# Graph layer with residual norm: the last block of 1024 nodes handled in two pieces, from the squares on

### What does this kernel compute?

```python
N, E = 50000, 50000        # nodes; edges, sorted by dst; 64 features, 128 hidden
msg   = relu(x[src] + edge_attr) + 1e-7
m     = segment_max(msg, dst, N)               # 0 where a node has no edge
e     = exp(msg - m[dst])
alpha = e / segment_sum(e, dst, N)[dst]
agg   = segment_sum(alpha * msg, dst, N)
h     = (agg + x) @ W1.T + b1                  # N x 128
h     = relu(layer_norm(h) * g1 + be1)         # over the 128 features
y     = h @ W2.T + b2                          # N x 64
out   = layer_norm(x + y)                      # over the 64 features, no scale or shift
```

### What was edited?

For block 48 alone, every step from the squares on is issued twice, each time for 512 of the 1024 nodes: first the even k (half 0), then the odd k (half 1). The semaphores count one more for that block. The second piece of the last matmul goes to the bank `ot_ps`, which before held the transposed sums. The store of the block stays one transfer, behind both pieces. All other blocks are issued as before.

```diff
--- before.py
+++ after.py
@@ -359,6 +359,17 @@
 
             return table[bass.ds(j * NODES, NODES), :].rearrange("(p k) c -> p k c", k=K)
 
+        def pieces(s):
+
+
+            if s.known and s.j == NB - 1:
+                return [(i, slice(i, i + 1), slice(i, K, 2)) for i in range(2)]
+            return [(0, slice(0, 2), slice(0, K))]
+
+        def y_of(i):
+
+            return y_ps if i == 0 else ot_ps
+
         block = ctx.enter_context(nc.Block())
 
         full_tiles, rest = divmod(E, P)
@@ -470,7 +481,7 @@
                         sp.dma_start(x_in[:, s.slot, :, :], node_rows(x, s.j)).then_inc(x_here[s.slot], 16)
                 s = slot.step(-9)
                 if s:
-                    wait(sp, normed, s.j + 1)
+                    wait(sp, normed, s.j + (2 if s.known and s.j == NB - 1 else 1))
                     if s.known and s.j == NB - 1:
                         sp.dma_start(out[s.j * NODES:N, :].rearrange("(p k) c -> p k c", k=K),
                                      res[0:tail_nodes, s.slot % 4, :, :]).then_inc(out_stored[s.slot], 16)
@@ -848,36 +859,42 @@
                     v.tensor_tensor(o_sum[:, s.slot % 2], agg[:, s.slot % 4], x_in[:, s.slot], ALU.add).then_inc(o_summed, 1)
                 s = slot.step(-2)
                 if s:
-                    dve.wait_ge(hinv_made, s.j + 1)
-
                     wait(dve, y_made, s.j - 1)
-                    v.scalar_tensor_tensor(h_n[:, s.slot % 2], h_ps[:, s.slot % 2], b1_c[:, 0:1], inv[:, s.slot % 2],
-                                           ALU.add, ALU.mult).then_inc(h_scaled, 1)
+                    for i, h, _k in pieces(s):
+                        dve.wait_ge(hinv_made, s.j + 1 + i)
+
+                        v.scalar_tensor_tensor(h_n[:, s.slot % 2, h], h_ps[:, s.slot % 2, h], b1_c[:, 0:1], inv[:, s.slot % 2, h],
+                                               ALU.add, ALU.mult).then_inc(h_scaled, 1)
                 s = slot.step(-4)
                 if s:
-                    dve.wait_ge(z_squared, s.j + 1)
                     wait(dve, zlog_made, s.j - 1)
-                    v.tensor_reduce(z_var[:, s.slot % 2, :], z_sq[:, s.slot % 2], AX_X, ALU.add).then_inc(zvar_made, 1)
+                    for i, _h, k in pieces(s):
+                        dve.wait_ge(z_squared, s.j + 1 + i)
+                        v.tensor_reduce(z_var[:, s.slot % 2, k], z_sq[:, s.slot % 2, k], AX_X, ALU.add).then_inc(zvar_made, 1)
                 s = slot.step(-3)
                 if s:
-                    dve.wait_ge(y_made, s.j + 1)
-                    v.tensor_tensor(z[:, s.slot % 4], y_ps.rearrange("p (k c) -> p k c", k=K),
-                                    x_in[:, s.slot], ALU.add).then_inc(z_made, 1)
-                    dve.wait_ge(z_made, s.j + 1)
-                    v.tensor_reduce(z_sum[:, s.slot % 2, :], z[:, s.slot % 4], AX_X, ALU.add).then_inc(z_summed, 1)
-                    dve.wait_ge(z_summed, s.j + 1)
-                    v.scalar_tensor_tensor(z[:, s.slot % 4], z_sum[:, s.slot % 2, :].rearrange(
-                        "p (k a) -> p k a", a=1).broadcast_to((P, K, C)), -1.0 / C, z[:, s.slot % 4],
-                        ALU.mult, ALU.add).then_inc(z_centered, 1)
+                    for i, _h, k in pieces(s):
+                        n = len(range(*k.indices(K)))
+                        dve.wait_ge(y_made, s.j + 1 + i)
+                        v.tensor_tensor(z[:, s.slot % 4, k], y_of(i)[:, 0:n * C].rearrange("p (k c) -> p k c", k=n),
+                                        x_in[:, s.slot, k], ALU.add).then_inc(z_made, 1)
+                        dve.wait_ge(z_made, s.j + 1 + i)
+                        v.tensor_reduce(z_sum[:, s.slot % 2, k], z[:, s.slot % 4, k], AX_X, ALU.add).then_inc(z_summed, 1)
+                        dve.wait_ge(z_summed, s.j + 1 + i)
+                        v.scalar_tensor_tensor(z[:, s.slot % 4, k], z_sum[:, s.slot % 2, k].rearrange(
+                            "p (k a) -> p k a", a=1).broadcast_to((P, n, C)), -1.0 / C, z[:, s.slot % 4, k],
+                            ALU.mult, ALU.add).then_inc(z_centered, 1)
                 s = slot.step(-4)
                 if s:
-                    dve.wait_ge(zinv_made, s.j + 1)
-
                     t = Step(s.turn, s.slot - 4, R)
                     if not t.known or t.j >= 0:
                         dve.wait_ge(out_stored[t.slot], 16 * t.turn + 16)
-                    v.tensor_tensor(res[:, s.slot % 4], z[:, s.slot % 4], z_inv[:, s.slot % 2, :].rearrange(
-                        "p (k a) -> p k a", a=1).broadcast_to((P, K, C)), ALU.mult).then_inc(normed, 1)
+                    for i, _h, k in pieces(s):
+                        n = len(range(*k.indices(K)))
+                        dve.wait_ge(zinv_made, s.j + 1 + i)
+
+                        v.tensor_tensor(res[:, s.slot % 4, k], z[:, s.slot % 4, k], z_inv[:, s.slot % 2, k].rearrange(
+                            "p (k a) -> p k a", a=1).broadcast_to((P, n, C)), ALU.mult).then_inc(normed, 1)
 
             pipeline(dve, nodes, NB, R, 1, 4, back=4 + 4)
 
@@ -993,20 +1010,24 @@
                 s = slot.step(-3)
                 if s:
                     wait(pe, z_made, s.j)
-                    t.matmul(y_ps, ones_b[:, :], b2_part[:, :].rearrange("p (a c) -> p a c", a=1).broadcast_to((3, K, C)),
-                             start=True, stop=False, skip_group_check=True)
-                    pe.wait_ge(h_relu, s.j + 1)
-                    for k in range(K):
-                        ins = t.matmul(y_ps[:, k * C:(k + 1) * C], h_n[:, s.slot % 2, k % 2, k // 2 * P:(k // 2 + 1) * P],
-                                       w2_t[:, :], start=False, stop=(k == K - 1), skip_group_check=True)
-                    ins.then_inc(y_made, 1)
+                    for i, _h, k in pieces(s):
+                        ks = range(*k.indices(K))
+                        n = len(ks)
+                        t.matmul(y_of(i)[:, 0:n * C], ones_b[:, :], b2_part[:, :].rearrange("p (a c) -> p a c", a=1).broadcast_to((3, n, C)),
+                                 start=True, stop=False, skip_group_check=True)
+                        pe.wait_ge(h_relu, s.j + 1 + i)
+                        for a, m in enumerate(ks):
+                            ins = t.matmul(y_of(i)[:, a * C:(a + 1) * C], h_n[:, s.slot % 2, m % 2, m // 2 * P:(m // 2 + 1) * P],
+                                           w2_t[:, :], start=False, stop=(a == n - 1), skip_group_check=True)
+                        ins.then_inc(y_made, 1)
                 s = slot.step(-1)
                 if s:
-                    pe.wait_ge(sq_made, s.j + 1)
                     wait(pe, hlog_made, s.j)
-                    for half in range(2):
-                        ins = t.matmul(var_ps[:, half, :], mean_w[:, :], sq[:, s.slot % 2, half, :], start=True, stop=True)
-                    ins.then_inc(var_made, 1)
+                    for i, h, _k in pieces(s):
+                        pe.wait_ge(sq_made, s.j + 1 + i)
+                        for half in range(*h.indices(2)):
+                            ins = t.matmul(var_ps[:, half, :], mean_w[:, :], sq[:, s.slot % 2, half, :], start=True, stop=True)
+                        ins.then_inc(var_made, 1)
                 s = slot.step(0)
                 if s:
                     pe.wait_ge(o_copied, s.j + 1)
@@ -1113,7 +1134,8 @@
                 if s:
                     act.wait_ge(h_made, s.j + 1)
                     wait(act, var_made, s.j - 1)
-                    a.activation(sq[:, s.slot % 2], h_ps[:, s.slot % 2], ACT.Square, bias=b1_c[:, 0:1]).then_inc(sq_made, 1)
+                    for i, h, _k in pieces(s):
+                        a.activation(sq[:, s.slot % 2, h], h_ps[:, s.slot % 2, h], ACT.Square, bias=b1_c[:, 0:1]).then_inc(sq_made, 1)
                 s = slot.step(0)
                 if s:
                     act.wait_ge(o_turned, s.j + 1)
@@ -1121,30 +1143,34 @@
                     a.activation(o_t[:, s.slot % 2], ot_ps, ACT.Copy).then_inc(o_copied, 1)
                 s = slot.step(-4)
                 if s:
-                    act.wait_ge(z_centered, s.j + 1)
                     wait(act, zvar_made, s.j - 1)
-                    a.activation(z_sq[:, s.slot % 2], z[:, s.slot % 4], ACT.Square).then_inc(z_squared, 1)
+                    for i, _h, k in pieces(s):
+                        act.wait_ge(z_centered, s.j + 1 + i)
+                        a.activation(z_sq[:, s.slot % 2, k], z[:, s.slot % 4, k], ACT.Square).then_inc(z_squared, 1)
                 s = slot.step(-2)
                 if s:
-                    act.wait_ge(h_scaled, s.j + 1)
-                    hv = h_n[:, s.slot % 2].rearrange("p h n -> p (h n)")
-                    a.activation(hv, hv, ACT.Relu, bias=vecs[:, 2:3], scale=vecs[:, 1:2]).then_inc(h_relu, 1)
+                    for i, h, _k in pieces(s):
+                        act.wait_ge(h_scaled, s.j + 1 + i)
```

(24 more changed lines are left out.)

### What does the profiler show before the change?

One profiled execution on the slowest core, in us unless ns is written; L12 is line 12 of the kernel. 1 busy time (PEld: TensorE's weight loads), 2 busy tenths in 40 slices (PEclk: granted clock), 3 DMA queues, 4 the chain that ended last, 5 costly groups with the idle time before them and its releaser, 6 DMA issues.

```text
span 829.7 us, 13686 instructions
## 1 busy us (share of the span) xinstructions
PE 663.4 (80%) x3359; PEld 394.6 (48%) x3359; DVE 714.4 (86%) x1262; ACT 657.0 (79%) x1227; POOL 568.5 (69%) x602
## 2 busy tenths in 40 slices
PE   1378778777787787767888874499999999999993
PEld 1245444554455444444444542255555555555552
DVE  4799999999999998898998978169889889889885
ACT  0578897798879777777777843289999999999993
POOL 7777777777777777777777770777777677777300
PEclk9999999999999989998888996599999999999995
DMA  6334455445444444444444335135455454555311
GB/s 103 55 85 108 104 122 121 101 103 125 116 103 101 104 109 111 113 110 101 104 103 102 88 77 178 47 92 151 133 153 147 135 148 142 129 145 143 94 51 48
DMA packets 143020, 91.45 MB, mean 110 GB/s; under 512 B 69668, under 2 KB 121078, under 8 KB 142986
## 3 DMA queue, kind: packets, MB, share of 16 engines
q1 hardware_dynamic: 117802, 64.53, 27.2%
q0 software_dynamic: 18816, 25.73, 16.1%
q10 hardware_dynamic: 6374, 0.90, 0.8%
HBM read 52.31 MB, written 38.79 MB: 110 GB/s over the span
## 4 chain that ended last, share of the span: by engine, by line
POOL 36%; PE 33%; issue 13%; DVE 4%; ACT 1%; DMA 1%; SPq 0%; POOLq 0%; DVEq 0%; ACTq 0%
POOL rows_in L519 34%; PE psum L1000 11%; PE psum L1008 10%; PE psum L1016 6%; PE psum L990 3%; PE psum L996 2%; POOL quot L535 2%; DVE state L729 1%; DVE hold L765 1%; DVE psum L752 0%; DMA rows_in<-in_x_dram,src_idx 0%; DVE state L797 0%; DVE hot_c L774 0%; DVE quot L745 0%; DMA quot<-seg_rows,pair_row 0%
## 5 line engine op out<-in xcount | busy, mean ns | idle before, releaser
L519 POOL DMA_INDIRECT rows_in<-in_x_dram,src_idx x368 | 348.2, 946 | 112.1 <-issue 111.5
L535 POOL DMA_INDIRECT quot<-seg_rows,pair_row x196 | 192.8, 984 | 88.5 <-issue 66.2
L1071 ACT ACTIVATE off_p<-node_ids,minus_p 128x128 bf16<-128x128 bf16 x392 | 119.2, 389 | 27.2 <-issue 27.2
L920 PE MATMUL psum<-state,ident 128*128 128x512 f32 x98 | 66.3, 764 | 60.4 <-DVE state L729 60.4
L1000 PE MATMUL psum<-w_t,same_bc 128*128 128x64 f32 x784 | 99.6, 281 | 0.0
L1000 PEld LDWEIGHTS psum<-w_t,same_bc 128*128 128x128 f32 x784 | 92.8, 194 | 11.3 <-issue 10.9
L1008 PE MATMUL psum<-state,mean_w 128*128 128x512 f32 x196 | 96.8, 616 | 1.6 <-ACT state L1116 1.6
L1064 ACT ACTIVATE psum<-psum 128x512 f32<-128x512 f32 x49 | 28.5, 582 | 67.6 <-PE psum L924 67.6
L729 DVE TENSOR_TENSOR_SCAN state<-same_bc,state,psum 128x512 f32<-128x512 f32 x49 | 62.2, 1270 | 22.9 <-PE psum L969 22.7
L774 DVE TENSOR_SCALAR hot_c<-col_ids,dst_c 128x196 bf16<-128x196 bf16 x392 | 76.0, 285 | 1.6 <-issue 1.4
L969 PE MATMUL psum<-ident,rows_in 128*128 128x128 f32 x392 | 59.6, 286 | 18.4 <-DMA rows_in<-in_x_dram,src_idx 18.4
(11 more groups left out here) (185 smaller groups left out, 1294.2 us busy)
## 6 DMA issues: line engine op xcount, KB each, us to landing
seg_rows<-row_out SPq DMA_DIRECT2D x98, 256.0 KB, 2.9
rows_in<-in_x_dram SPq DMA_DIRECT2D x48, 256.0 KB, 2.8
out_dram<-row_out SPq DMA_DIRECT2D x48, 256.0 KB, 2.1
rows_in<-in_edge_attr_dram SPq DMA_DIRECT2D x91, 128.0 KB, 2.5
rows_in<-in_x_dram,src_idx POOLq DMA_INDIRECT x368, 2.5
quot<-seg_rows,pair_row POOLq DMA_INDIRECT x196, 2.9
rows_in<-in_edge_attr_dram ACTq DMA_DIRECT2D x6, 128.0 KB, 4.1
rows_in<-in_x_dram,src_slot POOLq DMA_INDIRECT x24, 3.3
```

The lines of the kernel that those rows point to most:

```text
L519: nc.gpsimd.indirect_dma_start(out=x_src[:, slot, k, half, :], out_offset=None, in_=x, in_offset=bass.IndirectOffsetOnAxis(ap=which, axis= ...
L535: nc.gpsimd.indirect_dma_start(out=agg[:, j % 4, 2 * q:2 * q + 2, :].rearrange("p k c -> p (k c)"), out_offset=None, in_=seg_rows[:, :], i ...
L920: t.matmul(drop_ps[:, s.slot % 2, :], ident[:, :], state[:, 0, late(s.slot)], start=True, stop=False, skip_group_check=True)
L1071: ins = a.activation(off_p[:, 2 * k + half, :], node_ids[:, :], ACT.Abs, bias=minus_p[:, bass.ds(h.j * G + k, 1), half])
```

### How fast was the old version?

| | |
|---|---|
| time, median of 3 runs | 831.61 us (831.09 to 831.97) |
| the profiled execution | 831.9 us, its span 829.7 us |
| busy shares of the span: PE, DVE, ACT, POOL | 80%, 86%, 79%, 69% |
| mean granted TensorE clock | 0.928 of full speed |
| granted clock, 800 to 808 us / 813.7 to 818 us of the span | 1.00 / 0.50 |
| last store of the output issued / end of the span | 822.83 us / 829.7 us |

### What happened to the run time?

New time over old: 0.9983, so close to no change.

With the change the kernel takes 830.36 us (median of 14 runs, 829.23 to 831.25) against 831.65 us of the kernel before beside it (14 runs, 830.57 to 835.52): 0.9983 of the time, 95% interval 0.9975 to 0.9991. That is 1.3 us less by the medians, with 0.7 to 2.1 us inside the interval.

What follows compares the result with a forecast made beforehand. The last block was taken as one chain of dependent instructions, its gain behind the last matmuls: the last multiply ends near 821.7 us instead of 822.8, 1.1 us less. Forecast 830.5 us, between 829.8 and 831.5.

Steps and rivals of the forecast that it cites:

- The mechanism: Last block, second norm: the first piece's add, sum and centering run under the second piece's matmuls; whole gain 1.1 us.
- The half steps: Second piece, last block: VectorE's 0.68 us step of 512 columns becomes 0.42 us for 256, ScalarE's 0.63 us becomes 0.40.
- The logarithm: Last block's second norm: the small logarithm keeps its 0.29 us and comes twice.
- The overlap up to the centring: Behind the last matmuls: the second piece's three half steps end at 819.2 us instead of 820.1, a gain of 0.9 us.
- the rest behind it: From the centering to the last multiply's end near 821.7 us; doubled logarithm and exponential give back about 0.5; forecast at 0.2.
- The multiply of the block before: Block 47's undivided multiply follows the three half steps and takes VectorE to 819.9 us.
- the end of the last matmuls: TensorE, last block: both pieces do the same work behind nearly the same gate and end at about 817.9 us.
- A second term: Device time outside the profiled span: the prediction has no term for it.
- The strongest way to a miss: Last block: halved steps keep nearly full durations, doubled logarithm and exponential add 0.5 us: 832.1 us; no separate chance given.

### Why was the prediction right, and which step missed?

The forecast was 830.5 us, 1.1 us less than before, with all of the gain but 0.06 us behind the last matmuls. Measured were 830.36 us, 0.9983 of the time before (0.9975 to 0.9991), 1.3 us less by the medians. The mechanism was the forecast one, but that the number came so close is in part luck: the stretch from the last block's first matmul to the end of its last multiply became 0.79 us shorter (19.23 to 18.44 us), and 0.39 us more were saved where nothing was forecast, between the profiled span and the device time.

**The main cause is the overlap.** With the second norm of the last block in two pieces, the first piece's add, sum and centring run on VectorE while TensorE still works on the second piece, and only half steps stand behind the last matmul: from its end to the end of the last multiply 3.81 us in place of 4.84. With the same pieces but the first piece's add held back until all matmuls were done, it took 5.06 us, and the stretch 19.69 us: the gain was gone. That kernel took 1.0018 of the time before (0.9998 to 1.0038).

**The half steps were sized rightly.** 0.42 us was forecast for a VectorE step of 256 columns, worked out from 0.68 us for 512 and 0.35 us for 196; measured were 0.42 to 0.43. ScalarE's squares took 0.42 us where 0.40 was forecast. The logarithm stayed at 0.29 us whatever its width. The Trainium skill, page "VectorE: DVE Perf Modes", section "The TRN2 errata — SBUF-src ops pay a fixed extra latency per instruction", gives (N+151)/0.96 ns for an add of N fp32 columns, measured there at 512 and 2048. An estimate by that formula for 256 columns is 424 ns; this trace agrees, with 419 ns for the add.

**The overlap up to the centring, forecast at 0.9 us, was 0.79** (2.16 us from the last matmul to the centring's end before, 1.37 after), and the rest behind it, forecast at 0.2, was 0.24 (2.68 us before, 2.44 after). Both terms hold: 3.8 us behind the matmuls were forecast and 3.81 measured. The multiply of the block before, left undivided, which had been hidden under ScalarE's squares, did come onto the chain for 0.69 us, as forecast.

**The step that failed is the end of the last matmuls, forecast at about 817.9 us, 0.06 us sooner than before.** It took a matmul group in two pieces to cost what one group does. The last matmuls took 4.51 us in two pieces against 4.22 whole, 0.29 us more, at the lower clock in both. The bias matmuls in front took 0.39 and 0.32 us in place of 0.60, the sixteen others 1.90 and 1.91 us in place of 3.62. In the four other kernels with two pieces they took 4.41 to 4.52 us, in the two others with one 3.50 and 4.05, these with part of the time at the higher clock. They began 10.12 us after the block's first matmul, 0.05 us sooner than before. So the trace shows 1.03 + 0.05 - 0.29 = 0.79 us of gain, where 1.1 were forecast.

**A second term stood at nothing: the time outside the span.** The device time was longer than the profiled span by 2.18 us in 56 runs of the kernel before (2.12 to 2.24) and by 1.79 us with the change (1.75 to 1.83). A kernel with no pieces, in which only the order of waits is the new one, has 1.82 us, and one with the pieces and the old order 1.79 us, so the difference needs neither the pieces nor the new order of waits, and its cause stays open. 0.79 + 0.39 = 1.18 us, of the 1.3 us that the medians show.

**The prediction also did not see that the change exchanged two waits in seven steps of every block.** Where a step waits for two semaphores, one wait goes with the operation and the other becomes an instruction of its own in front of it. The wait that is written second becomes the separate one: the chain of the changed kernel names the lines of the late waits. Before, the late wait went with the operation, and a hand-over (from the end of one engine's step to the start of the next engine's) took 0.02 to 0.03 us; after, it takes 0.08 to 0.10 us. With the exchanged waits alone, and no pieces, the last block took 5.10 us behind its last matmul against 4.84, and 10.41 us ahead of it against 10.17. With the pieces and the old order the whole stretch took 18.33 us against 18.44 with the new one. The Trainium skill, page "Perfetto Trace Analysis", section "Identifying Dependency Chains", says that EventSemaphore instructions may stand in front of an instruction that waits for several engines; the traces here agree, and put 0.07 us on the one that is met last. Ahead of the last block the exchange cost nothing: 276.2 us from block 0's first matmul to the last block's first-layer ones in both kernels. TensorE was busy all the time from 550 to 800 us, and so did not wait on these hand-overs.

**The first part's pieces (squares, variance, ReLU) bring little.** With the old order of waits the last matmuls start 10.06 us after the block's first ones, against 10.17 before; with the new order the first part's pieces save 0.30 us (10.41 to 10.11), which pays for the exchange. With the second part (last matmul and second norm) alone in pieces 0.60 of the 0.79 us remain. With the first part alone in pieces the stretch was 19.26 us, no shorter than before. Why the first part can gain little: the last matmul waits until VectorE's add for block 47 has cleared the bank y_ps, whatever ReLU does.

**The strongest way to a miss, half steps that cost nearly as much as whole ones, did not come.** It would have needed a fixed part of over 0.6 us per step. The trace has 0.42 us for 256 columns against 0.68 us for 512, from which I estimate a fixed part of about 0.16 us (twice 0.42 less 0.68).

What stays open: what makes the 0.39 us outside the span, and one gap of 0.41 us on VectorE. Only one kernel had it, in which the last block went in pieces up to the centring and whole from there.

### What carries over to other kernels?

When the last tile of a pipeline runs alone, every step of it is latency, and cutting it in two pays where a long step of one engine can cover the next engines' work on the first piece; here 0.8 us. Without the overlap the same pieces made the stretch 0.46 us longer than before. Price such a cut with two terms: the halved steps by their fixed part, and the second matmul group (0.3 us more here). When a loop is put around a step, look at the order of its waits: with the one that is met last written second, each hand-over on the chain cost 0.07 us more. And when a gain is under 0.2% of the time, compare the spans as well as the times: 0.39 us of this one lay in neither kernel's trace.

### What did the runs show of the hardware?

- Which of two waits is met last matters: 0.02 to 0.03 us from the releasing instruction's end to the start if it goes with the operation, 0.08 to 0.10 us if it is an instruction of its own (shown by exchanging the two alone).
- Sixteen matmuls of 128 x 64 in one group took 3.62 us at 1.2 GHz (granted 0.50), behind a bias matmul of 0.60 us, and in two groups of eight 1.90 and 1.91 us, behind bias matmuls of 0.39 and 0.32 us.
- After the second-to-last block's matmuls TensorE's clock fell from 2.4 to 1.2 GHz once in the idle time that followed (at about 812.9 us, in the kernel before) and once only within the last matmuls, which had begun after 2.69 us of idle time (with the order of waits alone changed). The same 17 matmuls took 3.50 us at a mean grant of 0.63, 4.05 at 0.53 and 4.22 at 0.50.
- In two of the eight profiled executions TensorE's clock fell to 1.2 GHz once more, for about 10 us at the start of the second phase (granted 0.67 and 0.66 from 540 to 550 us, 1.00 in the other six). The stretch from block 0's first to block 48's last first-layer matmul took 280.9 us in both, and 276.1 to 277.9 us in the other six.
- ScalarE's logarithm took 0.29 us for 128 x 8 and for 128 x 4 columns alike.
- The device time exceeded the profiled span by 2.18 us in one program and by 1.77 to 1.82 us in seven others that differ from it in a few dozen lines of one phase.
